# Self attention's projection: one fp32 product, or three fp32r products of high and low parts

## The chip, the cores and the metric

The kernel is written by hand for one core of a Trainium2 chip. The core has a matrix engine (TensorE, in the profile PE, with its weight loads apart as PEld), a vector engine (VectorE, DVE), a scalar engine (ScalarE, ACT), a general engine (GpSimd, POOL), a queue that starts transfers (SyncE, SP) and 16 DMA engines. Each engine works through its own instruction stream in order; streams wait for one another by semaphores. The metric is the device time of one execution in microseconds (us), the median of several.

## The reference

Sixteen batches of 128 tokens with 128 features go through four blocks, each added to its input with a gate (tanh of a given number): a cross attention to 77 context tokens with strided keys, a transformer block with self attention and 8 experts (two of them for each token) beside a shared one, a context-to-query matching, and a layer of 16 small experts. The change is in the second block's self attention:

```
h = rmsnorm(X, norm1_w)
q = (h @ wq).reshape(B, S, 16, 8)
k = (h @ wk).reshape(B, S, 16, 8)
v = (h @ wv).reshape(B, S, 16, 8)
scores = einsum('bshd,bthd->bhst', q, k) * scale
ctx = einsum('bhst,bthd->bshd', softmax(scores), v)
X = X + ctx @ wo
```

X there is the layer norm of what the first block left. All data are fp32. So for each batch one matrix of 128 x 128 (the normalised tokens, turned so that features lie on partitions, times the column norm1_w) is multiplied with 128 x 384 weights (wq, wk and wv side by side).

## The kernel before, in words

Tokens of one batch fill the 128 partitions. The first block works on four groups of four batches, the second on one batch at a time, the experts on units of 128 rows. The program for each engine is one long unrolled list of instructions, with no loop on the chip.

Self attention is a software pipeline. On each engine a function `slot(of)` is called for a step s from -3 or -2 to 15, and does different stages for different batches in a fixed order: of(k) is the batch s + k, where there is one. What concerns the change, for one batch b:

- POOL, `normalised(b)` (L759): Z[:, b] = X * rs + nmr, from scales that `scales_of_group(g)` (L678) has computed for four batches at a time. The list ahead of the loop is at L819 to L830: scales of group 0, steps -3 and -2, and so on.
- TensorE, `turn_input(b)` (L1985): turns Z into columns 384 to 511 of PSUM bank 4.
- ScalarE, `turned_input(b)` (L990): copies it to XNT[b % 2], times norm1_w. In the list ahead of the steps (L1083) it comes behind the cross attention's `exp_group(2)` (L981).
- TensorE, `project(b)` (L1992): the product with wqkv, into columns 0 to 383 of bank 4.
- VectorE, `queries_and_keys(b)` and `values_apart(b)` (L1392, L1400): scale the result into T32 and VZ. ScalarE and POOL then split queries and keys into bf16 pieces (`high_queries`, `high_keys`, `split_keys`, `split_queries`).
- TensorE, `turn_keys`, `turn_queries`, four `scores(b, j)` (L1910) of four heads each; VectorE takes the `row_maximum(b, j)` (L1378) of each, then `maximum_in_pieces`; TensorE turns the queries with their maximum, and computes `scores_t(b, j)` (L1926); ScalarE exponentiates; TensorE sums `values` and `denominators`; VectorE divides (`context`, L1415); TensorE's `project_out(b)` (L1996) and VectorE's `attended_tokens(b)` (L1422) add the result to Z.

scores(b, j) with even j uses the rows 0 to 63 of the array, with odd j the rows 64 to 127; the same holds for scores_t.

Within one step the orders are these. TensorE (L2115): scores(s+2, 3), scores_t(s+1, 2), project_out(s), scores_t(s+1, 3), project(s+5), scores(s+3, 0 and 1), values(s+1, 0 and 1), the turned queries of s+2, values(s+1, 2 and 3), scores(s+3, 2), denominators(s+1), scores_t(s+2, 0 and 1), turn_keys(s+4), turn_input(s+6), turn_queries(s+4). VectorE (L1516): row maxima 0 and 1 of s+3, token_stats(s), row maximum 2, values_apart(s+5), context(s+1), turned_keys(s+4), row maximum 3, attended_tokens(s+1), maximum_in_pieces(s+3), queries_and_keys(s+6). `values_apart(b)` waits for the denominators of batch b - 4, which frees its buffer.

Ahead of the steps TensorE and VectorE finish the cross attention between the first projections. TensorE (L2171): turn_input(0), turn_group(3), four filler products (`keep_going`), project(0), strided_scores(3), turn_input(1), turn_probabilities(2), project(1), attend(2), turn_keys(0), turn_input(2), turn_queries(0), project(2), turn_probabilities(3). VectorE (L1552): queries_and_keys(0), values_apart(0), probabilities(2), less_row_maximum(3), queries_and_keys(1), values_apart(1), probabilities(3), turned_keys(0), attended(2), queries_and_keys(2), attended(3). `turn_probabilities(g)` waits for `probabilities(g)`.

The experts use fp32r products of high and low parts already: `gate_up(u)` (L2082) multiplies HHI and HLO, the rounded tokens and their remainder, with W0H and W0L. VectorE's `token_rest` (L1578) computes the remainder, four batches at once.

Of the kernel before, what the change touches and what calls it, by code (L numbers as in the profile page):

```python
# [305 lines left out]
def build(nc, a, out):  # L306
# [21 lines left out]
    with ExitStack() as ctx:  # L328
# [92 lines left out]
        with ExitStack() as early:  # L421
# [18 lines left out]
            wqkv = sbe("wqkv", [P, 3 * D])  # L440
            wo = sbe("wo", [P, D])
            XNT = [sbe(f"XNT{u}", [P, D]) for u in range(2)]
# [80 lines left out]
        c_sem = {n: sem(f"c_{n}") for n in ("t", "s", "bt", "at", "bbt", "hq", "hc", "o", "xn", "xt", "e3", "th", "thb", "at_sb", "hq_sb",  # L523
                                            "mx", "d", "bd", "a", "bb", "bc", "hcr", "w", "xh", "xu", "mv", "mv2", "xb", "sc", "sc2")}
        ln_chain = sem("ln_chain")

# [104 lines left out]
        def _(pool):  # L631
# [186 lines left out]

            scales_of_group(0)  # L819
# [114 lines left out]
        def _(act):  # L934
# [55 lines left out]
            def turned_input(b):  # L990
                act.wait_ge(b_sem["t"], b + 1)
                if b >= 2:
                    act.wait_ge(b_sem["qkv"], b - 1)
                act.activation(XNT[b % 2][:], PS[:, 4, 3 * D:4 * D], ACT.Copy, scale=n1w).then_inc(b_sem["xt"], 1)

# [86 lines left out]

            act.wait_ge(small_in, 16 * 2)  # L1083
# [191 lines left out]
        def _(dve):  # L1275
# [115 lines left out]

            def queries_and_keys(b):  # L1392
                dve.wait_ge(b_sem["qkv"], b + 1)
                if b >= 2:
                    dve.wait_ge(b_sem["split_k"], b - 1)
                    dve.wait_ge(b_sem["split_q"], b - 1)
                dve.tensor_scalar(T32[b % 2][:], PS[:, 4, 0:2 * D].rearrange("p (a d) -> p a d", a=2), r2[:, b:b + 1], None,
                                  ALU.mult).then_inc(b_sem["t32"], 1)
# [117 lines left out]
            def slot(of):  # L1516
# [15 lines left out]
                if of(3) is not None:  # L1532
                    row_maximum(of(3), 3)
                if of(2) == B - 1:
                    first_rows(0)
# [16 lines left out]
            dve.wait_ge(consts, 2)  # L1552
            queries_and_keys(0)
            values_apart(0)
            probabilities(2)
# [3 lines left out]
            probabilities(3)  # L1559
            turned_keys(0)  # L1560
# [248 lines left out]
        def _(pe):  # L1809
# [182 lines left out]
            def project(b):  # L1992
                pe.wait_ge(b_sem["xt"], b + 1)
                pe.matmul(PS[:, 4, 0:3 * D], XNT[b % 2][:], wqkv[:], start=True, stop=True).then_inc(b_sem["qkv"], 1)  # L1994

# [119 lines left out]
            def slot(of):  # L2115
# [13 lines left out]
                elif of(1) is not None:  # L2129
                    scores_t(of(1), 3)  # L2130
                if of(5) is not None:
                    project(of(5))
                if of(4) == B - 1:
                    turn_tokens(0)
                if of(3) is not None:
                    scores(of(3), 0)
# [322 lines left out]
```

## Time and profile before

| | us |
|---|---|
| timed, median of 3 runs | 437.83 |
| fastest and slowest of them | 435.83, 438.3 |
| profiled execution: span, first to last instruction | 474.4 |
| profiled execution: a time of its own beside the span | none is given |
| busy in the span: PE, DVE, ACT, POOL | 408.5, 307.1, 259.6, 284.4 |
| mean granted TensorE clock, share of the full one | 0.930 |

The profile is of one execution, times are us from the first instruction. A row of the order of time has the start, the duration, the engine, the line, the operation, the tiles written and read, and in brackets the idle time ahead of it and what ended that. TensorE's products are pipelined: the next starts before the last has ended, so what one costs the engine is read from start to start. An fp32 product is recorded as two instructions (x2).

### The profile page before, as it was taken

Reading aid. Unit: us, or ns where it says so; the run is one execution under the profiler, and the core shown is the slowest. Engines: PE = TensorE matmul, PEld = TensorE weight load, DVE = VectorE, ACT = ScalarE, POOL = GpSimd, SP = SyncE. Lnnn points to the kernel's source line nnn. Section 1 sums busy time; section 2 is a strip of 40 time slices with the busy share of each in tenths; the row PEclk is TensorE's granted clock in tenths of the full one; section 3 lists DMA queues with packets and bytes.
Section 4 is the critical chain, followed back from the end, with each engine's and each line's share of the span. In section 5 each row is a group of like instructions: output and inputs, shape, how many; then the busy total and the mean of one; then the engine's idle time right before and its main releaser. Section 6 shows DMA issues by size and latency. Waiting matters only on the chain.

```text
span 474.4 us, 10837 instructions
## 1 busy us (share of the span) xinstructions
PE 408.5 (86%) x3660; PEld 318.3 (67%) x3660; DVE 307.1 (65%) x881; ACT 259.6 (55%) x556; POOL 284.4 (60%) x538
## 2 busy tenths in 40 slices
PE   4868879999999967946997997789896999999996
PEld 3746556766677746735875786678684877887774
DVE  3655966888988844726632444276678695969664
ACT  1223455777777833514564587248667458374552
POOL 7795788777975355376287030737287644384552
PEclk9997987999999995976999899979999798999999
DMA  8900054000040003010533211102200000000000
GB/s 213 350 12 0 1 169 128 3 3 3 2 167 6 3 34 96 17 51 22 148 105 112 72 40 39 48 18 61 62 24 11 1 0 3 22 2 23 0 23 23
DMA packets 27229, 25.11 MB, mean 53 GB/s; under 512 B 2779, under 2 KB 24283, under 8 KB 26843
## 3 DMA queue, kind: packets, MB, share of 16 engines
q1 hardware_dynamic: 24840, 20.09, 13.6%
q0 software_dynamic: 2048, 4.20, 2.8%
q8 instruction: 31, 0.51, 0.4%
q14 instruction: 22, 0.18, 0.1%
q10 hardware_dynamic: 288, 0.14, 0.1%
HBM read 14.32 MB, written 10.09 MB: 51 GB/s over the span
## 4 chain that ended last, share of the span: by engine, by line
PE 60%; POOL 11%; DVE 9%; another core or an unknown queue 8%; issue 5%; ACT 3%; DMA 2%; POOLq 0%; SPq 0%; DVEq 0%; ACTq 0%
PE PS L2219 7%; PE PS L1960 4%; PE PS L2045 4%; PE PS L2206 4%; PE PS L2047 4%; PE PS L2046 4%; PE PS L1949 3%; PE PS L2099 3%; PE PS L2097 3%; PE PS L2098 3%; PE PS L1954 3%; PE PS L1994 3%; PE PS L1922 3%; PE PS L1937 2%
## 5 line engine op out<-in xcount | busy, mean ns | idle before, releaser
L931 POOL TENSOR_TENSOR HLO<-work,HHI 128x512 fp32r<-128x512 f32 x39 | 50.1, 1290 | 41.0 <-ACT HHI L1156 41.0
L1514 DVE TENSOR_TENSOR work<-PS,work 128x256 f32<-128x256 f32 x69 | 29.2, 423 | 47.3 <-ACT work L1112 33.6
L1112 ACT ACTIVATE work<-PS 128x256 f32<-128x256 f32 x69 | 26.4, 385 | 51.0 <-PE PS L2099 33.2
L2219 PE MATMUL PS<-W0D,work 128*128 (+1 forms) x276 | 46.3, 294 | 7.1 <-ACT work L1118 4.9
L876 POOL DMA_INDIRECT RAW<-YS,POS x32 | 30.7, 960 | 29.3 <-DMA YS<-YB 21.1
L1381 DVE TENSOR_REDUCE nmax<-PS 128x4 f32<-128x512 f32 x64 | 42.2, 683 | 9.4 <-PE PS L1922 9.2
L2219 PEld LDWEIGHTS PS<-W0D,work 128*128 128x128 f32 x276 | 39.6, 207 | 9.0 <-issue 8.1
L2206 PE MATMUL PS<-identf,work 128*128 128x128 f32 x138 | 28.9, 294 | 17.6 <-ACT work L1118 16.2
L988 ACT ACTIVATE EX<-PS 128x512 f32<-128x512 f32 x64 | 35.1, 604 | 13.1 <-PE PS L1937 12.9
L1163 ACT ACTIVATE work<-PS 128x512 f32<-128x512 f32 x40 | 23.9, 597 | 32.1 <-PE PS L2047 31.7
L2206 PEld LDWEIGHTS PS<-identf,work 128*128 128x128 f32 x138 | 18.8, 152 | 26.9 <-issue 17.8
L1618 DVE TENSOR_TENSOR work<-work,PS 128x512 f32<-128x512 f32 x40 | 27.4, 685 | 13.6 <-PE PS L2291 9.6
L2097 PE MATMUL PS<-W0H,HHI 128*128 (+1 forms) x69 | 35.1, 508 | 0.0
L859 POOL DMA_INDIRECT XS<-XG,POS x16 | 15.9, 992 | 26.8 <-DVE POS L1500 22.7
L1118 ACT ACTIVATE work<-PS 128x256 f32<-128x256 f32 x69 | 26.2, 379 | 9.7 <-PE PS L2206 4.9
L1624 DVE TENSOR_TENSOR work<-PS,work 128x512 f32<-128x512 f32 x40 | 27.6, 689 | 3.6 <-POOL HLO L931 2.5
L2099 PE MATMUL PS<-W0H,HLO 128*128 (+1 forms) x69 | 28.9, 419 | 0.0
L2098 PE MATMUL PS<-W0L,HHI 128*128 (+1 forms) x69 | 28.7, 416 | 0.0
L1156 ACT ACTIVATE HHI<-work 128x512 fp32r<-128x512 f32 x39 | 24.4, 626 | 6.5 <-DVE work L1624 6.3
L1006 ACT ACTIVATE QM<-PS 128x1024 bf16<-128x1024 bf16 x16 | 16.4, 1024 | 14.1 <-PE PS L1960 14.1
L2045 PE MATMUL PS<-HHI,W1H_down 128*128 128x512 f32 x40 | 21.8, 546 | 1.0 <-POOL HLO L931 1.0
L1106 ACT ACTIVATE HHI<-PS,columns 128x512 fp32r<-128x512 f32 (+1 forms) x17 | 11.4, 670 | 20.0 <-remote 16.6
(374 smaller groups left out, 1211.9 us busy)
## 6 DMA issues: line engine op xcount, KB each, us to landing
XB<-XS SPq DMA_DIRECT2D x11, 256.0 KB
YS<-YB SPq DMA_DIRECT2D x11, 256.0 KB
RAW<-in_first_gate_up_dram SPq DMA_DIRECT2D x1, 2304.0 KB, 12.5
XS<-XB SPq DMA_DIRECT2D x2, 960.0 KB, 5.4
W0D<-in_first_down_dram SPq DMA_DIRECT2D x1, 1152.0 KB, 14.8
X<-in_x_dram SPq DMA_DIRECT2D x4, 256.0 KB, 6.1
XS<-XB SPq DMA_DIRECT2D x1, 1024.0 KB, 6.9
out_dram<-X SPq DMA_DIRECT2D x3, 256.0 KB, 2.0
```

Source lines behind the costliest of these rows:

```text
L876: pool.indirect_dma_start(out=GY[:, gy_of(b), k, :], out_offset=None, in_=YS[s][:], in_offset=bass.IndirectOffsetOnAxis(ap=POS[s][:, k, i: ...
L931: pool.tensor_tensor(HLO[k % LAG][:], HH[k % 2][:], HHI[k % LAG][:].bitcast(F32), ALU.subtract).then_inc(m_sem["lo"], 1)
L988: act.activation(EX[j][:], PS[:, 2 + j % 2, :], ACT.Exp, scale=SCALE).then_inc(b_sem["exp"], 1)
L1381: dve.tensor_reduce(by_group[:, 4 * (j // 2):4 * (j // 2) + 4, j % 2], PS[:, j % 2, :].rearrange("p (h t) -> p h t", h=4), AX.X, ALU.max, ...
L1514: dve.tensor_tensor(HMU[u % 3], PS[:, UNIT_BANKS[u % 3], F0:2 * F0], SGU[u % 2], ALU.mult).then_inc(u_sem["mul"], 1)
L1624: dve.tensor_tensor(HH[k % 2][:], PS[:, 2 + k % 2, :], SG[k % 2][:], ALU.mult).then_inc(S["hid"], 1)
L2045: pe.matmul(PS[:, bank, :], high, x_high, start=start, stop=False)
L2097: pe.matmul(bank, HHI[q % NXH][:, x], high, start=True, stop=False)
L2098: pe.matmul(bank, HHI[q % NXH][:, x], low, start=False, stop=False)
L2099: pe.matmul(bank, HLO[q % NXH][:, x], high, start=False, stop=True).then_inc(u_sem["gu"], 1)
L2206: ins = pe.transpose(PS[:, 2, c * P:(c + 1) * P], HMU[u % 3][:, c * P:(c + 1) * P], identf[:])
L2219: ins = pe.matmul(y, HTU[u % 2][:, c * P:(c + 1) * P], weights_of(u, W0D, 2 * D, c * D, D), start=(c == 0), stop=(c == 1))
```

## The change

The weights and the turned input of self attention's projection are kept as a part rounded to fp32r and the remainder, also in fp32r, and three products (high x high, high x low, low x high) add up in one PSUM bank. WQH is ScalarE's copy of wqkv (`high_projection`), WQL is POOL's difference; ScalarE's copy of the turned input writes XTH in fp32r, and VectorE's new `rest_of_input(b)` reads the same PSUM tile and XTH and writes XTL. In TensorE's step, scores(s+3, 0) stands ahead of project. A semaphore that nothing used (thb) goes, one for the split weights (w_split) comes.

```diff
+            WQH, WQL = (sbe(n, [P, 3 * D], F32R) for n in ("WQH", "WQL"))
-            XNT = [sbe(f"XNT{u}", [P, D]) for u in range(2)]
+            XTH, XTL = ([sbe(f"{n}{u}", [P, D], F32R) for u in range(2)] for n in ("XTH", "XTL"))
...
+            pool.wait_ge(w_split, 1)
+            pool.tensor_tensor(WQL[:], wqkv[:], WQH[:].bitcast(F32), ALU.subtract).then_inc(w_split, 1)
             scales_of_group(0)
             batches(slot, -3, -1)
...
-                act.activation(XNT[b % 2][:], PS[:, 4, 3 * D:4 * D], ACT.Copy, scale=n1w).then_inc(b_sem["xt"], 1)
+                act.activation(XTH[b % 2][:], PS[:, 4, 3 * D:4 * D], ACT.Copy, scale=n1w).then_inc(b_sem["xt"], 1)
+
+            def high_projection():
+                act.wait_ge(wb_in, 16 * 2)
+                act.activation(WQH[:], wqkv[:], ACT.Copy).then_inc(w_split, 1)
...
+            high_projection()
             act.wait_ge(small_in, 16 * 2)
             turned_input(0)
...
+            def rest_of_input(b):
+                dve.wait_ge(b_sem["xt"], 2 * b + 1)
+                dve.scalar_tensor_tensor(out=XTL[b % 2][:], in0=PS[:, 4, 3 * D:4 * D], scalar=n1w, in1=XTH[b % 2][:].bitcast(F32),
+                                         op0=ALU.mult, op1=ALU.subtract).then_inc(b_sem["xt"], 1)
...
                 if of(3) is not None:
                     row_maximum(of(3), 3)
+                if of(6) is not None:
+                    rest_of_input(of(6))
...
             dve.wait_ge(consts, 2)
+            rest_of_input(0)
             queries_and_keys(0)
             values_apart(0)
+            rest_of_input(1)
             probabilities(2)
             less_row_maximum(3)
             queries_and_keys(1)
             values_apart(1)
             probabilities(3)
+            rest_of_input(2)
             turned_keys(0)
...
             def project(b):
-                pe.wait_ge(b_sem["xt"], b + 1)
-                pe.matmul(PS[:, 4, 0:3 * D], XNT[b % 2][:], wqkv[:], start=True, stop=True).then_inc(b_sem["qkv"], 1)
+                pe.wait_ge(b_sem["xt"], 2 * b + 2)
+                if b == 0:
+                    pe.wait_ge(w_split, 2)
+                to, high, low = PS[:, 4, 0:3 * D], XTH[b % 2][:], XTL[b % 2][:]
+                pe.matmul(to, high, WQH[:], start=True, stop=False)
+                pe.matmul(to, high, WQL[:], start=False, stop=False)
+                pe.matmul(to, low, WQH[:], start=False, stop=True).then_inc(b_sem["qkv"], 1)
...
+                if of(3) is not None:
+                    scores(of(3), 0)
                 if of(5) is not None:
                     project(of(5))
                 if of(4) == B - 1:
                     turn_tokens(0)
                 if of(3) is not None:
-                    scores(of(3), 0)
                     scores(of(3), 1)
```

## Rows read from the trace of the kernel before

**Rows 1.** The page: its span, and the chain that ended last by engine.

```profile
span 474.4 us, 10837 instructions
...
PE 60%; POOL 11%; DVE 9%; another core or an unknown queue 8%; issue 5%; ACT 3%; DMA 2%; POOLq 0%; SPq 0%; DVEq 0%; ACTq 0%
```

**Rows 2.** Busy time of each engine in two stretches, granted clock (PEclk), DMA share, GB/s.

```profile
37.31:43.00 5.69, 5.69 (x22) 4.90 (x22) 2.08 (x5) 1.49 (x3) 1.60 (x6) 0.50 0.00 0
81.28:143.01 61.73, 61.22 (x1127) 42.81 (x1126) 54.08 (x118) 46.63 (x86) 49.84 (x115) 1.00 0.10 35
```

**Rows 3.** VectorE in order of time, one step of the loop.

```profile
99.39 0.35 DVE L1405 TENSOR_SCALAR VZ<-PS,r 128x128 f32<-128x128 f32 x1 [0.42 <-PE PS L1954]
...
102.05 0.28 DVE L1424 TENSOR_TENSOR Z<-PS,Z 128x128 f32<-128x128 f32 x1
```

**Rows 4.** TensorE in order of time, the same step.

```profile
101.73 0.91 PE L1994 MATMUL PS<-wqkv,XNT 128*128 128x384 f32 x2
```

**Rows 5.** POOL in order of time, ahead of the loop.

```profile
32.22 0.23 POOL L683 TENSOR_SCALAR mean<-topf 128x4 f32<-128x4 f32 x1
...
36.71 0.89 POOL L761 TENSOR_SCALAR Z<-X,rs,nmr 128x128 f32<-128x128 f32 x2
```

**Rows 6.** TensorE in order of time, ahead of the loop.

```profile
37.31 0.45 PE L1990 MATMUL PS<-identf,Z 128*128 128x128 f32 x1 [3.57 <-POOL Z L761]
...
39.26 1.49 PE L1994 MATMUL PS<-wqkv,XNT 128*128 128x384 f32 x2
...
43.27 0.44 PE L1866 MATMUL PS<-identf,work 128*128 128x128 f32 x2
43.82 0.91 PE L1994 MATMUL PS<-wqkv,XNT 128*128 128x384 f32 x2
```

**Rows 7.** The chain of waits, 20 to 85 us: start, duration, what.

```profile
49.30 0.44 POOL T L773
...
69.05 0.44 POOL QS L776
```

**Rows 8.** The chain of waits, 85 to 135 us.

```profile
101.81 0.84 PE PS L1994 x2
102.65 0.34 PE PS L1922 x8
...
104.69 0.33 PE PS L1922 x4
```

**Rows 9.** TensorE in order of time, an fp32r triple of the units.

```profile
199.76 0.48 PE L2097 MATMUL PS<-W0H,HHI 128*128 128x512 f32 x1
200.08 0.39 PE L2098 MATMUL PS<-W0L,HHI 128*128 128x512 f32 x1
200.31 0.40 PE L2099 MATMUL PS<-W0H,HLO 128*128 128x512 f32 x1
200.55 0.38 PE L2206 MATMUL PS<-identf,work 128*128 128x128 f32 x2
```

**Rows 10.** One line, L1581 (`token_rest`): duration ns min/median/max, first and last start, forms.

```profile
L1581 DVE SCALAR_TENSOR_TENSOR HLO<-PS,columns,HHI x17: 610/751/754, 181.7 to 322.4; 128x512 fp32r<-128x512 f32 x14, 128x384 fp32r<-128x384 f32 x3
```

**Rows 11.** ScalarE in order of time, ahead of the loop.

```profile
33.29 0.42 ACT L956 ACTIVATE work<-work 128x256 f32<-128x256 f32 x1 [1.81 <-DVE work L1337]
...
41.37 0.52 ACT L1010 ACTIVATE KS<-T 128x384 bf16<-128x384 f32 x1 [2.13 <-DVE T L1397]
43.40 0.37 ACT L994 ACTIVATE XNT<-PS,columns 128x128 f32<-128x128 f32 x1 [1.50 <-PE PS L1990]
```

**Rows 12.** Single lines, L766 and L789: POOL's subtractions.

```profile
L766 POOL TENSOR_TENSOR T<-T,KS x16: 427/430/435, 42.0 to 146.9; 128x128 f32<-128x128 f32 x16
...
L789 POOL TENSOR_TENSOR W0L<-RAW,W0H x9: 1266/1275/1277, 79.5 to 133.3; 128x512 fp32r<-128x512 f32 x9
```

**Rows 13.** VectorE in order of time, ahead of the loop.

```profile
41.52 0.57 DVE L1342 TENSOR_REDUCE mxA<-work 128x64 f32<-128x256 f32 x1
...
43.24 0.43 DVE L1336 TENSOR_REDUCE mxA<-PS 128x64 f32<-128x256 f32 x1
```

More of the change, by code:

```diff
@@ L522, in build @@
         r1_sem = {n: sem(f"r1_{n}") for n in ("t", "lg", "ct", "h", "ht", "ct_sb", "lg_sb", "cs", "two", "low")}
-        c_sem = {n: sem(f"c_{n}") for n in ("t", "s", "bt", "at", "bbt", "hq", "hc", "o", "xn", "xt", "e3", "th", "thb", "at_sb", "hq_sb",
+        c_sem = {n: sem(f"c_{n}") for n in ("t", "s", "bt", "at", "bbt", "hq", "hc", "o", "xn", "xt", "e3", "th", "at_sb", "hq_sb",
                                             "mx", "d", "bd", "a", "bb", "bc", "hcr", "w", "xh", "xu", "mv", "mv2", "xb", "sc", "sc2")}
         ln_chain = sem("ln_chain")
+        w_split = sem("w_split")
         block = ctx.enter_context(nc.Block())
```

## The prediction

> **What bounds the kernel now.** I read the page's span and chain first, then the chain of waits over the attention stages, then each engine's order of time there. The span of the profiled execution is 474.4 us [rows 1], and the profile gives no time of that execution beside it. The timed median is 437.83 us, 36.6 us less. The chain that ended last has 8% of its span, 38 us, on "another core or an unknown queue" [rows 1]; in the order of time those pieces all lie after 170 us, in the expert stages. Self attention's loop ends ahead of that, so what is worked out here in us is added unscaled, to the span and to the median alike.
>
> Of 16 projections ten (batches 6 to 15) run between 81.28 and 143.01 us, in nine equal steps of 61.73 / 9 = 6.86 us; TensorE is busy for 61.22 of 61.73 us, VectorE for 54.08 [rows 2]. By shares that is TensorE's stage. But VectorE is nearly as full, and its order has a fixed place: `values_apart` starts when the denominators end, idle 0.42 us until then [rows 3]. From there `context`, `turned_keys` and the last `row_maximum` follow without a gap. TensorE's project starts 2.34 us after that start (99.39 to 101.73) [rows 3, 4]. Today project needs nothing of VectorE's from that step: ScalarE made XNT.
>
> Before the loop another engine bounds: POOL. Its scales of the first group start at 32.22, its first Z is made at 36.71 [rows 5], and TensorE sat idle 3.57 us until it [rows 6]. POOL then is on the chain again almost alone from 49.30 (`split_queries`) to 69.05 us [rows 7].
>
> **The change part by part.**
>
> *The three products.* Project is one fp32 product of 384 columns, 0.84 us from its start to the next start [rows 8]. fp32r triples stand in the units, 512 columns each: starts at 199.76, 200.08, 200.31, and the next at 200.55, so 0.32, 0.23, 0.24 us [rows 9]. At one column a cycle of the full clock, which 0.23 us for 512 says nearly, 128 columns fewer save 0.05 us each: 0.27 + 0.18 + 0.18 = 0.63 us. Gain 0.21 us a batch; bounds 0.05 (the triple at 0.79, as wide as measured) and 0.3.
>
> *The moved scores.* `scores(b,0)` and `scores(b,1)` today run together, 0.34 us for eight products; four alone take 0.33 [rows 8]. Parted, the first lies beside `scores_t(.,3)`, which uses the other half of the rows, or in a wait; the second alone takes 0.33. Cost between nothing and 0.33 us; I take -0.01, since the first now stands ahead of project, where TensorE waits anyway (next).
>
> *The remainder.* `rest_of_input` stands in VectorE's order behind the last `row_maximum`, where `attended_tokens` starts now, at 102.05 [rows 3]. Its form is `token_rest`'s: 0.61 us at 384 columns, 0.75 at 512 [rows 10], 0.14 per 128, so 0.61 - 2 x 0.14 = 0.33 at 128; the bounds are 0.28, the addition of a PSUM and an SBUF tile of that size [rows 3], and 0.61. I take 0.33, by the same operation. It ends at 102.38. From an engine's end to the waiting project 0.05 us go by (XNT ends at 43.77, project starts at 43.82) [rows 6, 11]. Project starts at 102.43 instead of 101.73: 0.70 later. ScalarE's part, which alone let project start at 101.73, is ready by then and costs nothing.
>
> Is the delay made up? Behind project stand scores, values, denominators on TensorE, and the next `values_apart` waits for them; from there VectorE's order brings the next remainder. So it is a closed loop: 0.70 - 0.21 - 0.01 = 0.48 us a step. Queued behind the waiting project are `scores(.,1)` and all of the step; behind `rest_of_input` on VectorE are `attended_tokens` and `maximum_in_pieces`, which TensorE wants only behind project and the scores, later by the same 0.7 us, so these stay hidden. Ten steps: **+4.8 us** (bounds: -2.2, where the remainder is never late, and 10 x (0.98 - 0.05) = +9.3). The six projections before 81 us lie in POOL's part or at the change of bound; I take nothing for them.
>
> *The weights' split.* `high_projection` comes in ScalarE's order behind `exp_group(2)`, which starts only at 33.29 and ends at 33.71 [rows 11]. A 384-wide copy takes 0.52 there (a 128-wide one 0.37) [rows 11], so it ends at 34.23. POOL's new wait stands ahead of `scales_of_group(0)`: reached at 32.22, released near 34.28. Its subtraction of 384 columns lies between 0.43 (128 wide) and 1.27 us (512 wide) [rows 12]; by width 0.99. The scales start at 35.27 instead of 32.22: **+3.0 us**, all on the chain, since nothing but POOL's Z keeps TensorE waiting [rows 6]. Bounds 2.3 and 3.4. Queued behind this wait on POOL are the scales, Z of batches 0 and 1, and all later splits.
>
> *VectorE's order ahead of the loop.* `rest_of_input(1)` now stands ahead of `probabilities(2)`. Today that starts at 41.52 and has ended when `less_row_maximum` starts, at 43.24: 1.72 us [rows 13]. TensorE's `turn_probabilities(2)` follows at 43.27 and project at 43.82 [rows 6]. With the change VectorE waits for the input of batch 1, which ScalarE has at 43.77 [rows 11]; then 0.05 + 0.33 + 1.72 bring `probabilities(2)` to 45.87 (all times before the 3.0 us), and TensorE, which turns them ahead of project(1), is later by 45.87 - 43.24 = 2.6 us. The triples of projections 0 to 2 give back a part, 0.2 to 0.5 us, as does the second turn of the same order at batch 2, where `probabilities(3)` is already late: **+2.1 us** at POOL's `split_queries(1)`, 49.30 [rows 7]. Bounds 0 (hidden) and 3.5.
>
> The sum is 3.0 + 2.1 + 4.8 = +9.9 us: a span of 484.3 us, and 437.83 + 9.9 = 447.7 us timed. Slots after the last projection, and the stages after, follow later by as much.
>
> **The rivals.**
>
> *The remainder is in time (faster).* If VectorE reaches it 0.7 us earlier than its order says, ten steps give back 0.22 each, -2.2, and if POOL's wait and the early order cost nothing either the time is 435.6 or a little less. The price decides at one place: the remainder must end before 101.7, and its place in VectorE's order begins at 102.05 [rows 3]. For it speak TensorE's 99% in that stage; against it all of VectorE's order. Chance 0.05.
>
> *Only one half is paid.* Start alone, with TensorE's gain in the loop: 437.83 + 5.1 - 2.2 = 440.7. Loop alone: 442.6. A split weight that is off the chain would need other work to hold TensorE at 37.31, and none is seen. Chance 0.15.
>
> *More is paid: TensorE's clock.* Ahead of project(0) the engine idled, the granted clock from there to 43.00 was 0.50 (the 1.2 GHz level) [rows 2], and the product took 1.49 us, against 0.91 a batch later [rows 6]. With the change it idles 3.0 us longer there and some 2.6 us again ahead of `turn_probabilities(2)`. If the half clock (1.2 of 2.4 GHz) then holds to batch 2, of the 6.0 us from 43.27 to 49.30 [rows 6, 7] half, TensorE's own, come twice, an estimate from those rows: 437.83 + 9.9 + 3 = 450.7. The Trainium skill ("TensorE: Matmul & The Clock Gate", Part 1) says that the idle engine's default is half rate, and that only activity lifts it; by that rule this rival would come in whenever the second wait falls into the warm-up, and the time would be 450.7. Chance 0.15.
>
> *Nothing shows.* The later stages take up the delay, because something with a time of its own ends them: 437.8. Their loads and scatters all start on events of this loop, which speaks against it. Chance 0.07.
>
> **How the numbers follow.** Forecast 447.7 us with chance 0.58. The range goes from 440, below the first half paid alone, to 453, the dearer clock with a remainder of 0.55 us (+2). A measurement of this kernel tells 0.5%, 2.2 us, from no change. Slower by more (over 440.0): forecast, the clock, most of the halves (0.13), 0.86. Within: "nothing shows" and 0.02 of the halves, 0.09. Faster: 0.05.
>
> **What would show it.** Right: POOL idle about 2 us until ScalarE's copy of the weights; `turn_input(0)` near 40.3; `probabilities(2)` behind the first two remainders; in the loop TensorE waits some 0.6 us for VectorE's remainder ahead of each project, and steps take 6.86 + 0.48 = 7.3 us; a triple takes 0.63 us. Wrong: no wait ahead of project (then the first rival), POOL's scales still at 32, or a remainder far from 0.33 us.

## The result and the profile after

The changed kernel takes 453.38 us (median of 4, 451.82 to 457.43), the kernel before 437.58 us beside it: a ratio of 1.0396, 95% interval 1.0339 to 1.0454, so 15.8 us slower. Forecast were 447.7, with 440 to 453 as the range. The direction is right; the time lies just outside, and 5.7 us of it need a cause. All medians here count every execution; the ratios leave out those more than 1.5% above the fastest of their kernel, which were one of each in e6, e8 (2007.52 us), e9, e14 and e17, and two in e7.

The page of the changed kernel, span and chain that ended last, answers to [rows 1]:

```profile
span 452.3 us, 10888 instructions
...
PE 63%; DVE 13%; POOL 9%; issue 6%; ACT 4%; DMA 3%; SPq 1%; POOLq 0%; DVEq 0%; ACTq 0%
```

The "another core or an unknown queue" of [rows 1] is gone. It belonged to that one execution: the unchanged kernel, profiled again (e1, below), has none of it either and a span of 432.9 us. So from here on e1 is what the changed kernel is compared with, in one scale of time.

Busy time by stretch (columns as in [rows 2]) for the nine steps from project(6) to project(15), first the changed kernel, then e1:

```profile
88.54:154.72 66.18, 63.69 (x1136) 46.46 (x1134) 56.11 (x128) 46.75 (x87) 52.36 (x120) 1.00 0.09 32
```

```profile
80.74:142.41 61.67, 61.22 (x1127) 42.85 (x1125) 54.07 (x118) 46.56 (x86) 49.92 (x116) 1.00 0.10 35
```

Nine steps take 4.5 us more. TensorE works only 2.5 us more by its busy time and now has 2.5 us with nothing in it, against 0.45. The loop begins 7.8 us late (88.54 against 80.74) and ends 12.3 us late. The rest, up to the 19.4 us between the two spans, comes after self attention.

The nine steps of the kernel before are not equal, as the prediction took them: in e1 six take 6.76 or 6.77 us, the other three 6.91, 7.21 and 6.94, a mean of 6.85. Those of the changed kernel take 7.34 to 7.42. Where a run's "steps" are given below, the commonest one is meant.

One step of the changed kernel, VectorE and then TensorE in order of time, answers to [rows 3, 4, 8]:

```profile
100.17 0.35 DVE L1419 TENSOR_SCALAR VZ<-PS,r 128x128 f32<-128x128 f32 x1 [0.42 <-PE PS L1973]
...
102.22 0.68 DVE L1390 TENSOR_REDUCE nmax<-PS 128x4 f32<-128x512 f32 x1
102.82 0.34 DVE L1403 SCALAR_TENSOR_TENSOR XTL<-PS,columns,XTH 128x128 fp32r<-128x128 f32 x1
103.08 0.28 DVE L1438 TENSOR_TENSOR Z<-PS,Z 128x128 f32<-128x128 f32 x1
```

```profile
102.75 0.38 PE L1941 MATMUL PS<-KT,QT 64*128 64x128 bf16 x4 [0.17 <-issue]
103.22 0.45 PE L2016 MATMUL PS<-WQH,XTH 128*128 128x384 f32 x1
103.50 0.34 PE L2017 MATMUL PS<-WQL,XTH 128*128 128x384 f32 x1
103.68 0.34 PE L2018 MATMUL PS<-WQH,XTL 128*128 128x384 f32 x1
103.95 0.39 PE L1941 MATMUL PS<-KT,QT 64*128 64x128 bf16 x4
```

Project starts 3.05 us after `values_apart`, where it started 2.34 us after it: 0.71 later, behind a remainder of 0.34 us. The triple takes 0.73 us from its first start to the next product (0.28, 0.18, 0.27).

The start of the changed kernel, the chain of waits; below it POOL's scales of group 0 and 1 (L685) in order of time, and TensorE's waits for the first Z and for `probabilities(2)`. They answer to [rows 5, 6, 11 to 13]:

```profile
33.70 0.42 ACT work L960
34.11 0.42 ACT WQH L1002
34.60 0.99 POOL WQL L822
35.59 0.20 POOL mean L685
...
45.88 0.38 ACT XTH L998
46.28 0.35 DVE XTL L1403
46.63 0.50 DVE mxA L1351
...
71.80 2.28 POOL p_d L690
74.15 0.22 POOL p_d L691
```

```profile
35.57 0.22 POOL L685 TENSOR_SCALAR mean<-topf 128x4 f32<-128x4 f32 x1
...
57.99 0.24 POOL L685 TENSOR_SCALAR mean<-topf 128x4 f32<-128x4 f32 x1
```

```profile
40.63 0.44 PE L2009 MATMUL PS<-identf,Z 128*128 128x128 f32 x1 [5.47 <-POOL Z L763]
...
48.22 0.47 PE L1885 MATMUL PS<-identf,work 128*128 128x128 f32 x2 [2.38 <-DVE work L1353]
```

ScalarE's copy, then POOL's subtraction, then the scales; the second remainder ahead of `probabilities(2)` (L1351): both chains of the forecast stand there, on the path that ended last. One piece nobody forecast: an operation of POOL on 128 x 8 numbers (L690) that takes 2.28 us, where the same line took 0.20 for group 0.

Late in the kernel, the stretch at half clock (the third number from the end is the granted clock; 0.50 is the 1.2 GHz level), and what TensorE did ahead of it, both of the changed kernel:

```profile
342.00:355.70 13.70, 13.30 (x50) 11.62 (x51) 8.19 (x34) 5.76 (x12) 7.47 (x14) 0.50 0.01 1
```

```profile
340.06 0.50 PE L2069 MATMUL PS<-H2H,W1H_up 128*128 128x512 f32 x1 [1.94 <-DVE work L1643]
...
342.40 1.14 PE L2359 MATMUL PS<-identf,AM 128*77 128x128 f32 x4 [1.38 <-DVE AM L1707]
```

The second expert layer runs 50 matmul instructions in 13.70 us here; e1 has 84 in 13.00 us at the same place of its program, at full clock:

```profile
329.00:342.00 13.00, 11.75 (x84) 10.82 (x85) 11.72 (x45) 7.97 (x17) 7.95 (x14) 1.00 0.00 1
```

### The profile page after: what moved, and what is told of

Its sections match the earlier page's. It is cut to its first block, busy times and chain, and to the rows that moved or that the text cites. A ratio compares the mean times of both kernels' runs of the same rounds, so it can differ in the third digit from the quotient of the medians.

```text
span 452.3 us, 10888 instructions
## 1 busy us (share of the span) xinstructions
PE 404.4 (89%) x3676; PEld 320.4 (71%) x3676; DVE 314.0 (69%) x897; ACT 259.8 (57%) x557; POOL 287.9 (64%) x539
## 4 chain that ended last, share of the span: by engine, by line
PE 63%; DVE 13%; POOL 9%; issue 6%; ACT 4%; DMA 3%; SPq 1%; POOLq 0%; DVEq 0%; ACTq 0%
PE PS L2244 6%; PE PS L2069 5%; PE PS L2071 4%; PE PS L2070 4%; PE PS L1968 4%; PE PS L1973 3%; PE PS L2121 3%; PE PS L2123 3%; PE PS L2122 3%; PE PS L2231 3%; PE PS L1979 3%; PE PS L1941 2%; DMA bo_r<-in_L_xattn_bo_dram 2%; DVE RDT L1431 2%; POOL RAW L880 1%
## 5 line engine op out<-in xcount | busy, mean ns | idle before, releaser
L1528 DVE TENSOR_TENSOR work<-PS,work 128x256 f32<-128x256 f32 x69 | 29.0, 422 | 31.4 <-ACT work L1121 30.5
L2244 PE MATMUL PS<-W0D,work 128*128 (+1 forms) x276 | 43.1, 279 | 1.5 <-DVE X L1608 1.5
L1172 ACT ACTIVATE work<-PS 128x512 f32<-128x512 f32 x40 | 23.9, 597 | 32.5 <-PE PS L2071 32.1
L992 ACT ACTIVATE EX<-PS 128x512 f32<-128x512 f32 x64 | 35.0, 604 | 12.4 <-PE PS L1956 12.3
L2244 PEld LDWEIGHTS PS<-W0D,work 128*128 128x128 f32 x276 | 36.2, 191 | 3.3 <-ACT work L1127 1.7
L2121 PE MATMUL PS<-W0H,HHI 128*128 (+1 forms) x69 | 33.3, 483 | 0.0
L1941 PE MATMUL PS<-KT,QT 64*128 64x128 bf16 x256 | 24.9, 219 | 5.5 <-issue 3.3
L2231 PE MATMUL PS<-identf,work 128*128 128x128 f32 x138 | 26.5, 274 | 3.6 <-ACT work L1127 3.0
L2123 PE MATMUL PS<-W0H,HLO 128*128 (+1 forms) x69 | 27.5, 399 | 0.0
L1014 ACT ACTIVATE QM<-PS 128x1024 bf16<-128x1024 bf16 x16 | 16.4, 1024 | 19.4 <-PE PS L1979 19.4
L2122 PE MATMUL PS<-W0L,HHI 128*128 (+1 forms) x69 | 27.3, 396 | 0.0
L1941 PEld LDWEIGHTS PS<-KT,QT 64*128 64x128 bf16 x256 | 14.4, 94 | 16.3 <-issue 9.5
L2231 PEld LDWEIGHTS PS<-identf,work 128*128 128x128 f32 x138 | 17.7, 142 | 11.0 <-issue 6.3
L863 POOL DMA_INDIRECT XS<-XG,POS x16 | 15.8, 989 | 15.0 <-DVE POS L1514 10.6
```

What stands on the lines that cost most here:

```text
L992: act.activation(EX[j][:], PS[:, 2 + j % 2, :], ACT.Exp, scale=SCALE).then_inc(b_sem["exp"], 1)
L1528: dve.tensor_tensor(HMU[u % 3], PS[:, UNIT_BANKS[u % 3], F0:2 * F0], SGU[u % 2], ALU.mult).then_inc(u_sem["mul"], 1)
L1941: ins = pe.matmul(PS[:, j % 2, i * P:(i + 1) * P], QT[b % 2][of_head, h // 2, :], KT[b % NKT][of_head, h // 2, :], start=True, stop=True)
L2121: pe.matmul(bank, HHI[q % NXH][:, x], high, start=True, stop=False)
L2122: pe.matmul(bank, HHI[q % NXH][:, x], low, start=False, stop=False)
L2123: pe.matmul(bank, HLO[q % NXH][:, x], high, start=False, stop=True).then_inc(u_sem["gu"], 1)
```

## The experiments

Times are medians; a ratio is to the kernel before, run beside it on the same chip (its medians lie between 436.3 and 437.7). The groups e1 to e4, e5 to e8, e9 to e12, e13 to e16 and e17 to e18 ran on different chips, so between groups the ratios are the better comparison; their intervals are some 2 us wide on either side, up to 4.

**e1, the kernel before again.** No edit.

> The kernel before, unchanged, for a second profile. Its first profiled execution had a span of 474.4 us against 437.6 timed, with 38 us of waits on an unknown queue after 170 us. If these belong to that one execution, the span is near 436 us now, the loop's steps are 6.77 us again, and its stages after the loop can be set against those of the changed kernel (last project_out at 184.4 us there): of the 15.8 us lost, 11.9 stand at the end of the loop and 3.9 are still to be placed. If they belong to the kernel, the span is above 460 again.

434.86 us, span 432.9, no unknown queue. The 38 us were no property of the kernel.

**e2, the split off the chain.**

```diff
-            pool.wait_ge(w_split, 1)
-            pool.tensor_tensor(WQL[:], wqkv[:], WQH[:].bitcast(F32), ALU.subtract).then_inc(w_split, 1)
             scales_of_group(0)
             batches(slot, -3, -1)
+            pool.wait_ge(w_split, 1)
+            pool.tensor_tensor(WQL[:], wqkv[:], WQH[:].bitcast(F32), ALU.subtract).then_inc(w_split, 1)
```

> The changed kernel, but POOL's wait for the split weights and its subtraction stand behind the scales of group 0 and the first two Z instead of ahead. Theory: they stood on the chain for 3.3 us, so the scales start at 32.2 instead of 35.6 and turn_input(0) 3.3 us earlier; time 453.4 - 3.3 = 450.1, somewhat more or less as VectorE's memset of XB and POOL's scales of group 1 meet elsewhere (up to 2 us). Rival: the wait only fills time that TensorE or VectorE need anyway (the order of VectorE holds the start): 453.

450.31 us, ratio 1.0285 (1.0214 to 1.0357): 3.1 us less than the change. POOL, in order of time, has its scales back where [rows 5] have them, and the subtraction behind Z costs nothing there:

```profile
32.73 0.22 POOL L685 TENSOR_SCALAR mean<-topf 128x4 f32<-128x4 f32 x1
...
37.19 0.88 POOL L763 TENSOR_SCALAR Z<-X,rs,nmr 128x128 f32<-128x128 f32 x2
38.04 1.00 POOL L824 TENSOR_TENSOR WQL<-wqkv,WQH 128x384 fp32r<-128x384 f32 x1
```

The time agrees with the theory, but its interval overlaps that of the change, and the trace puts the gain elsewhere. Up to project(5) this run is 3.2 us ahead of the change (77.67 against 80.84 us); at project(6) and at project(15) it is 1.3 ahead (87.26 against 88.54, 153.41 against 154.72). Between project(5) and project(6) its clock was at 0.50, from 76.1 to 82.9 us, where that of the change was at 1.00.

**e3, the remainder ahead.**

```diff
+                if of(6) is not None:
+                    rest_of_input(of(6))
                 if of(4) is not None:
                     turned_keys(of(4))
                 if of(3) is not None:
                     row_maximum(of(3), 3)
-                if of(6) is not None:
-                    rest_of_input(of(6))
```

> The changed kernel, but in each step VectorE makes the remainder ahead of turned_keys and the last row_maximum instead of behind them. Theory (the remainder's place sets the step): TensorE no longer waits ahead of project; the step falls from 7.34 us to 6.77 - 0.12 - 0.02 = 6.6 to 6.8, ten steps give 5.5 to 7 us, time 446.5 to 448. Rival (the step is longer because of TensorE's own work, the triple and the parted scores, or because VectorE is full): the step stays at 7.2 to 7.4, time 452 to 454.

453.69 us, ratio 1.0374 (1.0289 to 1.0459), steps of 7.22 us, hardly less: the theory missed, and the rival's numbers came out. The chain of waits shows which wait took the place of the one removed:

```profile
111.04 0.03 DVE XTL L1403
111.08 0.23 issue
111.31 0.69 DVE KT L1427
112.00 0.05 issue
112.05 0.40 PE PS L1941 x4
112.44 0.37 PE PS L2016
```

The remainder is ready, but scores(.,0) now stands ahead of project and needs KT, which comes behind the remainder. The move that looked free is a second bar across the same path.

**e4, the split alone, in the kernel before.** The copy on ScalarE, the wait and the subtraction on POOL; the projection stays one fp32 product.

> The kernel before with nothing but the split of the weights added: ScalarE's copy, POOL's wait for it and its subtraction, at the changed kernel's places (nobody reads the result). Theory: 437.6 + 3.3 = 440.9. Rival, that the wait costs nothing by itself: 437.6. If VectorE's memset of XB meets POOL's scales as in the changed kernel, up to 2 us more.

444.33 us, ratio 1.0178 (1.012 to 1.0236): 7.6 us, where 3.3 were expected (neither theory nor rival). At the end of self attention this kernel is 2.1 us behind e1; then comes a stretch at half clock at the place shown above, and behind that the delay is 8 to 8.8 us. This run, without any of the three products, pointed to the late stages.

**e5, e6, the scores back.** e5 is e3 with scores(.,0) behind project again; e6 is the change with that alone.

```diff
-                if of(3) is not None:
-                    scores(of(3), 0)
                 if of(5) is not None:
                     project(of(5))
...
                 if of(3) is not None:
+                    scores(of(3), 0)
                     scores(of(3), 1)
```

> VectorE's remainder ahead of turned_keys and the last row maximum (as in the run before), and scores(.,0) behind project again, as in the kernel before; nothing else of the change undone. Theory (the remainder's place and the moved scores are two waits of the same step, and each alone keeps project late): TensorE's step falls from 7.34 to 6.77 - 0.11 (the fp32 product's 0.84 us less the triple's 0.73) = 6.66 us, ten steps give 6.8 us back, and the time is near 446.6. Rival (VectorE's added 0.34 us itself is the price, wherever it stands): steps stay at 7.2, and the time stays between 452 and 454.

> The change with scores(.,0) behind project again, and the remainder left where the change put it. Theory (while the remainder ends last, the moved scores cost nothing, since TensorE waits there anyway): steps of 7.3 to 7.4 us and 453 to 455 us. Rival (the moved scores are a price of their own, 0.2 to 0.3 us a step): steps of 7.1 us and 451 us or less.

e6: 457.21 us (1.0402, 1.0341 to 1.0463), steps of 7.36 us: the moved scores cost nothing while the remainder ends last. e5: 451.57 us (1.0346, 1.0305 to 1.0386) with steps of 6.77, as in the kernel before and not the 6.66 expected; the time fell by 1.8 us where 6.8 were expected. Its nine steps take 4.3 us less than those of the change (61.84 against 66.18) but began 1.0 us later, and the late stretch at half clock is here as it is in the change; what took the rest is not shown. Where the triple's gain went, TensorE of e5 in order of time shows: the eight scores take 0.47 us from start to start (104.10 to 104.57) instead of 0.34 [rows 8].

```profile
104.10 0.54 PE L1941 MATMUL PS<-KT,QT 64*128 64x128 bf16 x8
104.57 0.32 PE L1968 MATMUL PS<-EX,VZ 128*32 128x128 f32 x4
```

By the program `scores(.,1)` needs the last row maximum of the batch before, which a remainder ahead of it makes later.

**e7, e8, the start.** e7 is the change with one line moved, `rest_of_input(1)` behind `less_row_maximum(3)`. e8 undoes all places: e2, e5, e7, and VectorE's memset of XB moved right behind `rest_of_input(0)`.

```diff
             rest_of_input(0)
+            dve.memset(XB[:], 0.0).then_inc(zeros, 1)
             queries_and_keys(0)
             values_apart(0)
-            rest_of_input(1)
             probabilities(2)
             less_row_maximum(3)
+            rest_of_input(1)
             queries_and_keys(1)
```

> The change with one line moved in VectorE's order ahead of the steps: rest_of_input(1) behind probabilities(2) and less_row_maximum(3), not ahead of them. Theory (the early place costs 4.3 us at POOL's scales of the second group: the 2.1 that were worked out, and the longer stretch at half clock that they bring): those scales start near 53.7 instead of 57.99, and the time is near 449. Rival 1 (only the worked out part is there, and the clock falls as long anyway): 451.3. Rival 2 (the delay comes from the first wait alone, not from this order): 453.4.

> All pieces together: POOL's wait and subtraction behind the first scales and Z, rest_of_input(1) behind less_row_maximum(3), the remainder ahead of turned_keys, scores(.,0) behind project again, and VectorE's memset of XB right behind rest_of_input(0), where POOL has nothing to do. Theory (each part of the delay was a place in an order, and the products are worth 0.11 us each): the start as in the kernel before, steps of 6.66 us, about 436.5; with the late stretch at half clock that four of the changed kernels show and the kernel before does not, 5 us more, 441.5. Rival (three products and a remainder in place of one product cost by themselves): 443 or more with steps over 6.8.

e7: 454.68 us (449.07 to 457.74), nothing that can be told from the change, though its scales of group 1 start 20.1 us after those of group 0, where the change has 22.4 and e1 18.1. Its theory (those scales near 53.7, 449 us) missed: they start at 55.23. e8: 444.35 us, ratio 1.0151 (1.0109 to 1.0194), steps of 6.77 us. At the end of self attention it is 2.6 us behind e1, at its own end 10.0. Neither theory for e8 gives that; once more the late stages.

**e9 to e11, fillers against the late fall.** Products that nothing reads, in the two idle stretches shown above: in the change (e9), the kernel before (e10) and e8 (e11).

```diff
-    247: "attention:2 token_weights:2",
+    246: "keep:12",
+    247: "keep:8 attention:2 token_weights:2",
...
+            def keep(n):
+                bank_is_free(7, "attention", 2)
+                keep_going(n, PS[:, 7, 0:P])
```

> The change, with products added that nothing reads (12 and 8 turns of the identity into a free part of bank 7) in TensorE's two idle stretches of 1.94 and 1.38 us ahead of the second layer's turned attention, where the granted clock then fell to 0.5 for 13.7 us. Theory (the fall follows on these idle stretches and costs the last stages 5 us or more): the clock stays at 1.0 there, from the fifth rounded token part of the second experts on the kernel takes 112 to 115 us instead of 119.7, and the time is 447 to 449. Rival (the fall has another cause, or the stage is bound elsewhere): the clock still falls near 342, and the time stays at 453 to 455.

> The kernel before with the same added products. Its two profiled executions took 116.8 and 111.6 us from that same point, with and without a stretch at half clock. Theory (the fall is a matter of the idle stretches and meets the kernel before in some of its executions): they all look like the faster one, 434 to 436. Rival (the kernel before does not need it; the fillers only take time): 436.5 to 439.

> The run with all places in the orders repaired, with the same added products. Theory: what is left of its delay, 8 us over the kernel before, is half clock in the late stages (5 us) and a slower start (2 us): 439 to 440. Rival (the late delay of that run, of which some lay already ahead of this place, is not the clock here): 443 to 445.

e9: 447.92 us (1.0232, 1.0176 to 1.0288), 5.5 less than the change. e10: 434.35 us (0.9959, 0.9919 to 0.9999), 2.3 less than the kernel before, barely told from nothing. e11: 436.63 us (1.0018, 0.9978 to 1.0057), 7.7 less than e8 and less than its theory and its rival had. By the ratios the three gains are 7.2, 1.8 and 5.8 us. At this place the stretch at half clock is gone in every profile with fillers. The one of e9 is of its execution of 456.8 us: there the clock is at 1.00 where the change's fell, but was at 0.50 from 279.6 to 293.2 us, ahead of the fillers. e8 by stretches, then TensorE's fillers in e11 and e11 by stretches at the same place:

```profile
336.00:342.80 6.80, 6.45 (x26) 5.79 (x28) 4.33 (x16) 2.10 (x4) 2.51 (x9) 0.50 0.01 2
```

```profile
325.51 1.47 PE L1832 MATMUL PS<-identf 128*128 128x128 f32 x12
...
328.41 1.04 PE L1832 MATMUL PS<-identf 128*128 128x128 f32 x8
...
329.96 0.66 PE L2359 MATMUL PS<-identf,AM 128*77 128x128 f32 x4 [0.51 <-DVE AM L1708]
```

```profile
322.00:335.00 13.00, 10.55 (x68) 8.44 (x67) 12.09 (x31) 9.08 (x25) 8.60 (x17) 1.00 0.01 1
```

The kernel before met this fall in some of its executions as well: its first profile has it, by stretches,

```profile
367.40:374.30 6.90, 6.90 (x27) 5.89 (x28) 4.31 (x16) 2.23 (x4) 2.53 (x9) 0.51 0.00 0
```

and e1 has not. The profiled execution of each changed kernel without fillers had it there, for 6.8 to 17.1 us. TensorE's pause ahead of the second layer's `up` products tells these executions apart, the first profile of the kernel before and then e1:

```profile
365.04 0.50 PE L2045 MATMUL PS<-H2H,W1H_up 128*128 128x512 f32 x1 [1.93 <-DVE work L1624]
```

```profile
327.40 0.50 PE L2045 MATMUL PS<-H2H,W1H_up 128*128 128x512 f32 x1 [0.39 <-DVE work L1624]
```

In all ten profiles with the fall (before, the change, e2 to e8, e12) this pause is 1.91 to 1.94 us; in e1, the only one without fillers and without the fall, it is 0.39, and in those with fillers 0.60 to 0.64. So the long pause and the fall go together, in the kernel before as well. VectorE's additions of expert rows ahead of it (X<-RAW,CW,X) take 3.94 us in the first profile of before and in the change, 3.17 in e1.

**e12, no remainder.** The third product takes XTH once more, and no remainder is computed: this kernel leaves out the low part of the input and computes another result. Split and scores are as in e2 and e5.

```diff
-                pe.wait_ge(b_sem["xt"], 2 * b + 2)
+                pe.wait_ge(b_sem["xt"], b + 1)
...
-                to, high, low = PS[:, 4, 0:3 * D], XTH[b % 2][:], XTL[b % 2][:]
+                to, high, low = PS[:, 4, 0:3 * D], XTH[b % 2][:], XTH[b % 2][:]
```

> The three products alone: no remainder is computed, the third product takes the high part again, POOL's wait and subtraction stand behind the first scales and Z, and scores(.,0) behind project as in the kernel before. Left out: VectorE's 16 remainders. Theory (the triple is worth 0.11 us a step where nothing else binds, and the remainder's 0.3 us on VectorE were what took this gain away): steps of 6.66 us instead of the 6.77 of the run with the remainder ahead and the scores back. Rival (VectorE's own order sets 6.77 us, with the remainder or without): 6.77 again. The start: near the kernel before, 0 to 1 us late at the loop; the time between 434 and 441, by whether the late clock falls.

437.47 us (1.0019, 0.9985 to 1.0053), steps of 6.65 us as expected, the commonest; all nine, project(6) to project(15), with three longer ones as before:

```profile
80.03:140.97 60.94, 60.13 (x1136) 44.37 (x1135) 53.49 (x118) 46.57 (x86) 50.11 (x116) 1.00 0.10 35
```

So three products are worth 0.12 us in the commonest step, 0.08 in the mean of the nine (60.94 against 61.67 in e1). With the remainder in either place that was tried, on VectorE, this gain is gone (6.77 in e5 and e8, 7.34 in the change).

**e13, values ahead of the scores.** e11 with values(.,0) between project and the scores.

```diff
                 if of(5) is not None:
                     project(of(5))
...
+                if of(1) is not None:
+                    values(of(1), 0)
                 if of(3) is not None:
                     scores(of(3), 0)
                     scores(of(3), 1)
                 if of(1) is not None:
-                    values(of(1), 0)
                     values(of(1), 1)
```

> The repaired change with the late fillers, and values(.,0) of the step moved ahead of scores(.,0 and 1). In that run's steps the eight score products take 0.47 us instead of 0.34: they wait for the last row maximum, which the remainder ahead of it makes 0.27 us later. Theory (this wait alone takes the triple's gain away): values stand in the wait, steps fall from 6.77 to 6.65, as in the run without a remainder, and the time from 436.6 to 435.4. Rival (the later scores delay VectorE's next row maxima by as much): steps of 6.77 or more, 436.6 to 438.

440.19 us (1.0099, 1.0066 to 1.0133), worse, steps of 7.21. TensorE in order of time names a wait that neither theory had:

```profile
101.47 0.34 PE L2019 MATMUL PS<-WQH,XTL 128*128 128x384 f32 x1
102.16 0.43 PE L1969 MATMUL PS<-EX,VZ 128*32 128x128 f32 x8 [0.35 <-ACT EX L993]
102.52 0.41 PE L1942 MATMUL PS<-KT,QT 64*128 64x128 bf16 x8
```

The values stand behind ScalarE's exponentials, the scores behind the values. That the scores' wait alone takes the triple's gain was thereby not shown by removing it; e12 shows only that it goes with the remainder.

**e14 to e18, the start and the loop, all with the fillers.** All are e9 with further pieces undone, by the edits above: e14 the order (e7's line), e15 the memset, e16 the loop (e5's two moves), e17 order and memset, e18 split (e2) and loop.

> The change with the late fillers (447.9) and rest_of_input(1) moved behind less_row_maximum(3). Theory (the early place costs at the loop what was worked out in the prediction, 2.1, or the 2.6 by which the first run of this edit came to the loop earlier): 445.3 to 445.8. Rival (most of it is given back before the steps of the loop, as that run's 0.7 us at the loop's end say): 447.2.

> The change with the late fillers (447.9) and VectorE's memset of XB right behind rest_of_input(0), away from POOL's scales of the fourth group, one of whose operations took 2.27 us instead of 0.20 beside it. Theory (the collision is on the chain): 2 us less, 445.9. Rival (those scales are not what the loop waits for): 447.9.

> The change with the late fillers (447.9), the remainder ahead of turned_keys and scores(.,0) behind project; the start as in the change. Theory (the loop's price is 0.57 us in each of ten steps): 442.2. Rival (the start's clock and the loop are one, so that a part comes back elsewhere): 444 to 446.

> The change with the late fillers (447.9), with both places in VectorE's start undone: rest_of_input(1) behind less_row_maximum(3), and the memset right behind rest_of_input(0). Each alone gave nothing (447.8 and 447.9). All places undone gave 436.6, 11.3 less; the split was worth 3.1 and the loop 3.7 by runs of their own, which leaves 4.5. Theory (the two cover one another, and the 4.5 are theirs): 443 to 444. Rival (while POOL waits for the split weights, neither is on the chain): 446.5 to 448.

> The counterpart: late fillers, POOL's wait and subtraction behind the first Z, the remainder ahead of turned_keys and scores(.,0) behind project; VectorE's order ahead of the loop and its memset as in the change. Theory (those two cost 4.5 where the rest is repaired): 441. Rival (they are no price by themselves, and split and loop together give back all): 436.5 to 438.

| | us | ratio (95%) | against e9, by medians | by ratios |
|---|---|---|---|---|
| e9 | 447.92 | 1.0232 (1.0176 to 1.0288) | | |
| e14 order | 447.82 | 1.0236 (1.018 to 1.0292) | -0.1 | +0.2 |
| e15 memset | 447.91 | 1.0256 (1.0211 to 1.0301) | 0.0 | +1.0 |
| e16 loop | 444.20 | 1.0178 (1.0137 to 1.0219) | -3.7 | -2.4 |
| e17 order and memset | 443.86 | 1.0157 (1.0105 to 1.0209) | -4.1 | -3.3 |
| e18 split and loop | 441.24 | 1.0108 (1.0069 to 1.0147) | -6.7 | -5.4 |
| e11 all four | 436.63 | 1.0018 (0.9978 to 1.0057) | -11.3 | -9.3 |

e17 and e18 came out as their theories said, and their gains, 4.1 and 6.7, nearly make the 11.3 of e11. e16 came out at its rival's lower end. e14 and e15 missed their theories and came out at their rivals. Their intervals are 2 to 2.5 us wide on either side, so each alone is inconclusive; that order and memset cover one another is the reading that e17 supports, with that width.

A rival of this reading is left: the clock of the start. Between 30 and 95 us the profiles are at 0.50 for 30.6 us (e9), 24.0 (e14), 37.5 (e15), 13.6 (e17), 30.8 (e18) and 13.6 (e11), so the runs that gained from order and memset are also those with 17 us less at half clock. These stretches differ between executions of one and the same start as well: e8 and e11 have the same orders up to the loop, 23.9 and 13.6 us at half clock, and reach project(6) at 82.81 and 80.04 us. No run holds the clock and moves the memset alone, so what part of the gain is the clock's is not shown.

What the memset does, VectorE and then POOL of the changed kernel in order of time:

```profile
72.16 1.76 DVE L1584 MEMSET XB<- 128x2048 f32 x1 [0.38 <-issue]
```

```profile
71.52 0.20 POOL L689 TENSOR_TENSOR p_d<-rs 128x8 f32<-128x8 f32 x1
71.80 2.27 POOL L690 TENSOR_TENSOR p_d<-p_d,var 128x8 f32<-128x8 f32 x1
```

POOL's product of two 128 x 8 tiles ends 0.15 us after the memset does, having started ahead of it. In e1 the memset fell beside one longer operation of POOL, and only 0.60 us went to the next. No single place decided how the two met: with `rest_of_input(1)` moved the operation still takes 2.26 and 2.25 us (e7, e14), with the split moved 2.14 and 2.18 (e2, e18), and with the split alone, without any remainder, one like it takes 0.77 (e4). With the memset moved (e8, e11, e13, e15, e17) no operation of these scales is held up.

## Why the prediction was wrong

- **What bounds what: right.** POOL ahead of the loop, and VectorE's fixed order from `values_apart` on, are on the chain where the forecast put them.
- **The weights' split, +3.0: right on the chain, its worth at the end less sure.** Copy 0.51 (0.52 forecast), subtraction 0.99 (0.99), scales at 35.57 (35.27). Taken off the chain it gave 3.1 back (e2), but only 1.3 of that stands at project(15); added alone to the kernel before it cost 2.1 us up to the last `project_out` (e4). That 3.0 and 3.1 lie so close is in part luck.
- **VectorE's order ahead of the loop, +2.1: right in its mechanism, the sum of the start wrong.** TensorE waited for `probabilities(2)` (2.38 us), which stood behind the second remainder. But the start is later than 5.1 us: project(2) by 7.0 against e1 (54.10, 47.14), project(4) by 9.8 (70.47, 60.70), the loop by 7.8, and e1 was itself at half clock shortly ahead of the loop (70.0 to 76.8). The step that failed is "I take nothing for them", said of the first six projections, with the assumption that everything else of the start would only be shifted. Shifted, the memset came to lie fully across POOL's scales of group 2, and the stretches at half clock lasted longer. Order and memset together were worth 3.3 to 4.6 (e17, and e18 against e11), where 2.1 were taken; how much of that is the memset and how much the clock is open.
- **The loop, +4.8: right mechanism, the size in part by luck.** Project is 0.71 us later behind `values_apart` (0.70 forecast), the remainder 0.34 (0.33). The triple was mis-sized: 0.73, not 0.63, as its last product takes 0.27 to the next start, not 0.18; why is not shown. So the gain is 0.11 a step, not 0.21. The commonest step grew by 0.57 (6.77 to 7.34), not by 0.48; but the three longer steps of the kernel before grew less (by 0.43, 0.13 and 0.42), which the prediction's equal steps did not have, so that nine steps are 66.18 - 61.67 = 4.5 us longer, 0.50 each. TensorE's wait was to be some 0.6 us; it has 0.28 us a step with nothing in it, as `scores(.,0)` stands in the wait. By undoing the loop alone 3.7 us came back (e16; 2.4 by the ratios).
- **"-0.01, since the first now stands ahead of project, where TensorE waits anyway": true only of the change as it stands** (e6). With the remainder moved ahead the same place of the scores holds project back (e3).
- **"The stages after follow later by as much": the step that failed.** They did not. TensorE's idle times of 1.94 and 1.38 us in the second expert layer were followed by 13.7 us at half clock; with them filled the changed kernel takes 5.5 us less, the kernel before 2.3 less (e9, e10). Some 3 us of the 15.8 are this difference (5.4 by the ratios). In the two profiles the delay grows from 12.3 us at project(15) to 19.4 at the end. The rival of the clock had the mechanism and looked for it only ahead of the loop: there too the clock was at 0.50 longer (31.4 to 45.1, 48.5 to 55.3 and 58.7 to 62.1 us, against 32.4 to 42.7 and 70.0 to 76.8 in e1), which was the condition of that rival; no run separates what it cost.
- **The account.** By medians: late clock 3.2 (5.5 less the 2.3 that the kernel before has of it); split and loop 6.7; order and memset, with what the start's clock has of it, 4.6; a rest of 2.3 between the repaired change and the kernel before, both with fillers (436.63, 434.35). Together 16.7, against the 15.8 measured. By the ratios the four are 5.4, 5.4, 3.9 and 2.6. Each is a difference of two neighbouring runs, so that the sum closes proves little, and each is good to some 2 us. Of the rest, e11 has 1.4 us by the loop's start, where the first three remainders still stand on VectorE's way; what the other 0.9 is was not taken apart.
- **What stays open.** That the long pause goes ahead of the late fall, and that filling the pauses removes it, is shown; the pause was 1.91 to 1.94 us in every profile with the fall, 0.39 in e1. Why VectorE comes late at this place in the changed kernels, and in the kernel before in one execution and not in the other, is not. How the gain of order and memset divides between POOL's wait and the clock is not shown either.

No version here that keeps the three products beats the kernel before: the best, e11, equals it. The kernel before with the fillers (e10) is 0.4% faster, at the edge of what its interval allows.

## What to carry to other kernels

A cheaper product on one engine is worth what the loop lets through: read first which engine's order brings its inputs, and count a new operand on that engine at its full length, wherever it stands in the order. When a step is shifted, look at what it comes to lie beside, and at the idle times of stages far behind it, before writing "later by as much". And when a repair alone gives nothing, run its pair, with the granted clock of each run beside it: two covers of one delay each look free, and a longer stretch at half clock can hide a gain or feign one.

## What the runs showed of the hardware

An operation of POOL that starts beside VectorE's memset (1.76 us) ends only behind it, again and again: 2.27, 2.26, 2.25, 2.17 us (the change, e9, e14, e3) where 0.20 is usual. The Trainium skill ("SBUF — State Buffer", Who interferes with whom) has VectorE and GpSimd share a pair of ports that one of them holds for a whole instruction while the other is blocked; the trace agrees in that POOL was released 0.15 us after the memset's end. The same section says of trn2 that a VectorE instruction with at most one SBUF input does not contend outside the two-port modes; which mode this memset ran in no row shows, and here it did block POOL.

With the split ahead of its scales, POOL's start hung on ScalarE's chain, and wandered with it: the scales of group 0 start between 35.1 and 39.1 us in the profiled kernels that have it there, between 31.7 and 32.8 in those that have not.

TensorE's clock fell behind two short idle times, of 1.91 to 1.94 and 0.96 to 1.38 us, and 20 small products that nothing reads in them were worth 2.3 to 7.7 us by medians, 1.8 to 7.2 by ratios. The Trainium skill ("TensorE: Matmul & The Clock Gate", What's actually happening) says that the clock's monitor runs freely and is not reset by a kernel's start. The same kernel has the fall in one execution and not in the next (the first profile of before, and e1), which fits, but is no test of it: the pause ahead differs between the two as well (1.93 and 0.39 us).
